# First attention layer of a four-layer graph network: whole-column softmax and sums, or column groups with a running maximum

### What does this kernel compute?

```python
def gat_layer(x, src, dst, W, a_s, a_d, b, concat):     # edges, then one self loop per node
    h = (x @ W).reshape(N, H, C)                        # H = 2 heads, C = 64
    alpha_s = jnp.einsum('nhc,hc->nh', h, a_s)
    alpha_d = jnp.einsum('nhc,hc->nh', h, a_d)
    logits = jax.nn.leaky_relu(alpha_s[src] + alpha_d[dst], 0.2)
    m = jax.ops.segment_max(logits, dst, num_segments=N)
    e = jnp.exp(logits - m[dst])
    s = jax.ops.segment_sum(e, dst, num_segments=N)
    a = e / s[dst]
    out = jax.ops.segment_sum(h[src] * a[:, :, None], dst, num_segments=N)
    ...
h = gat_layer(x, src, dst, W1, as1, ad1, b1, concat=True)    # the layer that changes
out = gat_layer(h, src, dst, W2, as2, ad2, b2, concat=False)
```

### What does the change do?

`att1` works in the four column groups of `GROUPS` (10, 8, 4 and 3 chunks), which lose their fifth member for the cosine stage too. As soon as the columns of a group are gathered, VectorE makes logits, a running maximum (a scan), the factors by which older sums shrink, and scans masses and features with these factors as multiplier; each scan starts from the last column of the group before. `merge_own` brings in the self loop and divides; ScalarE now makes the node's own part in each chunk, 16 small activations. All weighting is on VectorE; GpSimd only gathers. The carry between partitions is left out of the chunks: it concerns one segment per partition, the one that began in an earlier partition. Mixed rows are stored to a new table `ED` as well; after the last chunk one row per partition is fetched from it, mended with the carries, multiplied again and scattered over its row of `H2`. `first_ends` finds those places early. The order of the segments compares integers directly, without three copies to float.

```diff
-GROUPS = (0, 10, 18, 22, 24, 25)
+GROUPS = (0, 10, 18, 22, 25)
...
+        def running_softmax(dve, s, rows, at, n, sums, weigh):
+            a, b = (NC * c for c in groups[n])
+            c = slice(a, b)
+            for h in range(H):
+                done = dve.tensor_tensor(scales[:, 2 + h, c], rows[:, c, at + h], dens[h][:, c], ALU.add)
+            v.link(done)
+            for h in range(H):
+                done = dve.scalar_tensor_tensor(scales[:, 2 + h, c], scales[:, 2 + h, c], 0.2, scales[:, 2 + h, c], ALU.mult, ALU.max)
+            v.link(done)
+            for h in range(H):
+                done = dve.tensor_tensor_scan(peaks[:, h, a + 1:b + 1], pen_f[:, c], scales[:, 2 + h, c], peaks[:, h, a:a + 1], ALU.add, ALU.max)
+            v.link(done)
+            for h in range(H):
+                dve.tensor_tensor(scales[:, 2 + h, c], scales[:, 2 + h, c], peaks[:, h, a + 1:b + 1], ALU.subtract)
+                done = dve.tensor_tensor(scales[:, h, c], peaks[:, h, a:b], peaks[:, h, a + 1:b + 1], ALU.subtract)
+            v.link(done)
+            for h in range(H):
+                done = dve.scalar_tensor_tensor(scales[:, h, c], scales[:, h, c], 0.0, pen_f[:, c], ALU.min, ALU.add)
+            done.then_inc(s.args, 1)
+            dve.wait_ge(s.exps, 2 * n + 1)
+            for h in range(H):
+                done = dve.tensor_tensor_scan(masses[:, h, c], scales[:, h, c], scales[:, 2 + h, c], masses[:, h, a - 1:a] if a else 0.0, ALU.mult, ALU.add)
+            v.link(weigh(dve, c))
+            for h in range(H):
+                for f in range(D):
+                    done = dve.tensor_tensor_scan(sums[h][:, c, f], scales[:, h, c], sums[h][:, c, f], sums[h][:, a - 1, f:f + 1] if a else 0.0, ALU.mult, ALU.add)
+            v.link(done)
...
 # VectorE
-                attention_dve(dve, s1, xa, D + 1)
-                v.link(weigh1(dve, v, VECTOR_COLS))
-                dve.wait_ge(s_shared, 1)
                 sums = (xa[:, :, 0:D], vb)
+                for n, (start, end) in enumerate(groups):
+                    dve.wait_ge(s_got[n], got_done(n, 1))
+                    running_softmax(dve, s1, xa, D + 1, n, sums, weigh)
+                    merge_own(dve, s1, n, 1.0)
+                    for i in range(start, end):
+                        u, c, w = i % 2, slice(i * NC, i * NC + NC), slice((i - start) * NC, (i - start) * NC + NC)
+                        parts = (n_sq[u], n_in[u])
+                        for h in range(H):
+                            done = dve.tensor_tensor(parts[h][:, :, :], sums[h][:, c, :], wide(mixes[:, h, w]), ALU.mult)
+                        v.link(done)
+                        dve.wait_ge(s1.own, i + 1)
+                        for h in range(H):
+                            done = dve.tensor_tensor(e_dup[u][:, :, h, :], e_dup[u][:, :, h, :], parts[h][:, :, :], ALU.add)
+                        done.then_inc(s1.x, 1)
+                ends_in(dve, s1, sums)
+                dve.wait_ge(s_first, 16)
...
 # TensorE
+                for start, end in groups:
+                    for i in range(start, end):
+                        turn_chunk(i)                 # waits for s1.x of i
+                        if i > start:
+                            heads_chunk(i - 1)        # waits for turned_sb of i - 1 and row of i - 2
+                    heads_chunk(end - 1)
+                ends_pe(pe)
...
 # ScalarE
+                def own_chunk(i, start):
+                    u = i % 2
+                    act.wait_ge(s1.loaded[u], ROWS_DONE * (i // 2 + 1))
+                    if i >= 2:
+                        act.wait_ge(s1.turned, i - 1)
+                        act.wait_ge(s1.mixed[u], ROWS_DONE * (i // 2))
+                    for c in range(NC):
+                        w = (i - start) * NC + c
+                        for h in range(H):
+                            done = nc.scalar.activation(e_dup[u][:, c, h, :], r_x1[u][:, c, 0:D], ACT.Copy, scale=mixes[:, 2 + h, w:w + 1])
+                    done.then_inc(s1.own, 1)
+                for n, (start, end) in enumerate(groups):
+                    logits_act(act, s1, n)
+                    if n:
+                        turned_chunk(start - 1)
+                        row_chunk(start - 1)
+                    merged_act(act, s1, n)
+                    act.wait_ge(s1.args, 3 * n + 3)
+                    for i in range(start, end):
+                        own_chunk(i, start)
+                        if i > start:
+                            turned_chunk(i - 1)
+                            row_chunk(i - 1)
+                turned_chunk(ECH - 1)
+                row_chunk(ECH - 1)
+                ends_act(act, s1)
...
 # SyncE
+                for i in range(ECH):
+                    u = i % 2
+                    sp.wait_ge(s1.x, i + 1)
+                    rows_dma(sp, edge_rows(ED, i // 2, u, 2 * D), flat(e_dup[u][:, :, :, :].rearrange("p c h f -> p (c h f)")), s1.mixed[u])
+                    if i + U < ECH:
+                        load(i + U)
+                    sp.wait_ge(s1.row, i + 1)
+                    rows_dma(sp, edge_rows(H2[0:EDGES], i // 2, u, W2ROW), flat(r_h2[u][:, :, :]), s1.stored[u])
```

More of the change, by code:

```diff
@@ L155, in build @@
         r_x1 = [sb(f"r_x1{u}", [P, NC, W1ROW]) for u in range(U)]
-        x_t = [sb(f"x_t{u}", [D + 1, NC * P]) for u in range(U)]
+        both_x_t = sb("x_t", [128, U * NC * P])
+        x_t = [both_x_t[0:D + 1, u * NC * P:(u + 1) * NC * P] for u in range(U)]
         row_mean = sb("row_mean", [128, 1])
@@ L994, in order_dve, with first_ends @@
         def order_dve(dve):
-            dve.tensor_copy(key[:, :], key_i[:, :])
-            dve.tensor_copy(key_prev[:, :], prev_i[:, :])
-            v.link(dve.tensor_copy(key_next[:, :], next_i[:, :]))
             segments_dve(dve)
+        def first_ends(dve, place, tmp, at):
+            v.link(dve.tensor_tensor(first_end[:, :], reach_f[:, :], last[:, :], ALU.mult))
+            v.link(dve.tensor_tensor(tmp, first_end[:, :], place, ALU.mult))
+            dve.tensor_reduce(at[:, 0:1], tmp, AX, ALU.add)
+            v.link(dve.tensor_reduce(at[:, 1:2], first_end[:, :], AX, ALU.add))
+            dve.tensor_copy(first_i[:, :], at[:, 0:1])
+            v.link(dve.tensor_scalar(at[:, 1:2], at[:, 1:2], 1.0, -float(FAR), ALU.subtract, ALU.mult))
+            v.link(dve.tensor_tensor(at[:, 1:2], at[:, 0:1], at[:, 1:2], ALU.add))
+            dve.tensor_copy(first_scat_i[:, :], at[:, 1:2])
+            v.link(dve.tensor_scalar(pass_pen[:, :], reach_f[:, J - 1:J], 1.0, -LOW, ALU.subtract, ALU.mult))
         def last_only(dve, to, tmp):
             v.link(dve.tensor_scalar(tmp, more[:, :], float(FAR), None, ALU.mult))
-            v.link(dve.tensor_tensor(tmp, key[:, :], tmp, ALU.add))
+            v.link(dve.tensor_tensor(tmp, key_i[:, :], tmp, ALU.add))
             v.link(dve.tensor_copy(to, tmp))
@@ L1038, in _ @@
                 v.link(dve.tensor_copy(heads[1][:, :], norm_place[:, :, 1].bitcast(I32)))
+                first_ends(dve, heads[1][:, :], heads[0][:, :], carry_in)
                 over_segments(dve, "hold", [norm_d[:, :], heads[1][:, :]])
@@ L1196, in project_act, with got_done @@
             pairs(nc.scalar, ECH, body)
+        groups = list(zip(GROUPS, GROUPS[1:]))
+        s_got = [sem(f"s_got{n}") for n in range(len(groups))]
+        def got_done(n, passes):
+            return 16 * NC * (groups[n][1] - groups[n][0]) * passes
         s0 = phase("gate", "tanh_in tanh centred squares var dev x1 turned turned_sb terms row", "stored")
@@ L1324, in attention_pe @@
             over_segments_pe(pe, "sum", 2)
-        s1 = phase("att1", "gathered logits exps x turned turned_sb h2 row", "loaded stored")
+        s1 = phase("att1", "args exps own x turned turned_sb h2 row", "loaded mixed stored")
+        s_first = sem("s_first")
         xa, vb = rows_of(0, W1ROW), rows_of(J * W1ROW, D)
@@ L1348, in weigh3 @@
             return eng.tensor_tensor(xc[:, at, :], xc[:, at, :], wide(heads[0][:, at]), ALU.mult)
+        GCOLS = NC * max(end - start for start, end in groups)
+        scales = both_x_t[0:P, 0:4 * J].rearrange("p (k j) -> p k j", k=4)
+        mixes = both_x_t[0:P, 4 * J:4 * J + 4 * GCOLS].rearrange("p (k j) -> p k j", k=4)
+        peaks = both_x_t[0:P, 4 * J + 4 * GCOLS:6 * J + 4 * GCOLS + 2].rearrange("p (h j) -> p h j", h=H)
+        masses = both_x_t[0:P, 6 * J + 4 * GCOLS + 2:8 * J + 4 * GCOLS + 2].rearrange("p (h j) -> p h j", h=H)
@@ new lines, in build, with own_logits @@
+        pass_scaled = w1_t_diag[:, 0:P]
+        small = sb("small", [P, 32])
+        peak_in, peak_all, end_exp = small[:, 0:2], small[:, 2:4], small[:, 4:8]
+        first_peak, first_mass, mass_in = small[:, 8:10], small[:, 10:12], small[:, 12:14]
+        first_top, first_exp, first_sum, first_keep = small[:, 14:16], small[:, 16:20], small[:, 20:22], small[:, 22:26]
+        assert 8 * J + 4 * GCOLS + 2 <= U * NC * P
+        def own_logits(dve):
```

(126 more changed lines are left out.)

146 lines of the change are left out of this document (92 added, 54 removed).

### What does the profiler show before the change?

How to read it: one execution, slowest core, us unless ns; L and a number is a source line. 1 busy time by engine, 2 the same in 40 slices (tenths; PEclk the granted TensorE clock), 3 DMA queues, 4 the chain that set the end, 5 groups by cost and what they waited for, 6 DMA issues and landing times. The chain is left out here.

```text
span 4409.0 us, 34986 instructions
## 1 busy us (share of the span) xinstructions
PE 1412.7 (32%) x5413; PEld 1227.1 (28%) x5413; DVE 2464.0 (56%) x5060; ACT 960.3 (22%) x2420; POOL 2506.3 (57%) x2417
## 2 busy tenths in 40 slices
PE   2889267773240003644400000000000047336121
PEld 2888267763130002533200000000000036225121
DVE  5555166662878868762088853333884524354454
ACT  1555144442120001211100012222000025224110
POOL 6777777777007730027740047777027777777677
PEclk9555555555555555655555555555555557557555
DMA  2666244442011101224403345555000035445000
GB/s 79 190 190 189 75 125 141 137 135 75 22 44 34 27 8 39 88 71 114 122 0 96 99 120 153 149 152 152 10 5 20 20 90 169 123 115 150 17 18 18
DMA packets 247215, 394.76 MB, mean 90 GB/s; under 512 B 77573, under 2 KB 84983, under 8 KB 247163
## 3 DMA queue, kind: packets, MB, share of 16 engines
q1 hardware_dynamic: 170362, 322.94, 24.1%
q0 software_dynamic: 76800, 71.34, 8.0%
HBM read 185.11 MB, written 211.07 MB: 90 GB/s over the span
## 5 line engine op out<-in xcount | busy, mean ns | idle before, releaser
L784 PE MATMUL banks<-ident,cross_in 125*2 125x125 f32 (+3 forms) x26 | 10.5, 404 | 1845.1 <-DVE cross_in L807 1224.5
L570 PE MATMUL banks<-node_w,x_t 65*125 65x200 f32 x1600 | 551.2, 536 | 0.0
L784 PEld LDWEIGHTS banks<-ident,cross_in 125*2 125x2 f32 (+3 forms) x26 | 3.0, 116 | 1849.7 <-DVE cross_in L807 1227.6
L570 PEld LDWEIGHTS banks<-node_w,x_t 65*125 65x125 f32 x1600 | 514.6, 329 | 4.1
L225 POOL DMA_INDIRECT edge_rows<-x_rows,src_i x400 | 387.9, 970 | 138.4 <-issue 128.9
L225 POOL DMA_INDIRECT edge_rows<-h_rows,src_i x200 | 192.3, 961 | 397.7 <-POOLq L1350 333.5
L225 POOL DMA_INDIRECT edge_rows<-x_rows,key_i x200 | 195.0, 975 | 356.4 <-DMA norm_s<-sorted_pairs 295.8
L238 POOL DMA_INDIRECT x_rows<-r_x,src_scat_i x200 | 220.8, 1104 | 122.0 <-issue 62.4
L238 POOL DMA_INDIRECT out_dram<-n_out,scat_i x200 | 221.3, 1107 | 79.7 <-issue 62.0
L613 DVE TENSOR_REDUCE n_var<-n_sq 125x8 f32<-125x512 f32 x125 | 85.7, 686 | 308.3 <-ACT n_sq L627 308.2
L238 POOL DMA_INDIRECT norm_rows<-edge_rows,scat_i x200 | 211.8, 1059 | 65.0 <-issue 65.0
(11 more groups left out here) (331 smaller groups left out, 4805.2 us busy)
## 6 DMA issues: line engine op xcount, KB each, us to landing
h_rows<-r_h SPq DMA_DIRECT2D x125, 462.0 KB
x_rows<-r_x SPq DMA_DIRECT2D x125, 241.5 KB
x_rows<-r_x SPq DMA_DIRECT2D x125, 224.0 KB
r_x<-x_rows SPq DMA_DIRECT2D x125, 224.0 KB
x_rows<-n_out SPq DMA_DIRECT2D x125, 224.0 KB
n_in<-in_x_dram SPq DMA_DIRECT2D x100, 224.0 KB
n_c<-x_rows SPq DMA_DIRECT2D x100, 224.0 KB
out_dram<-n_out SPq DMA_DIRECT2D x100, 224.0 KB
```

The costliest lines, as they stand in the source:

```text
L570: done = pe.matmul(product[h][:, n // 2, n % 2, :], x_t[u][:, at:at + P], node_w[:, :], start=True, stop=True)
L784: pe.transpose(bank[0][0:cols, 0:rows], frm, ident[0:rows, 0:rows]).then_inc(s_tout, 1)
```

### What were the times without the change?

| | before |
|---|---|
| median of three runs | 4405.99 us |
| profiled execution, own time | 4410.77 us |
| its span | 4409.0 us |
| VectorE (DVE) busy | 2464.0 us (56%) |
| GpSimd (POOL) busy | 2506.3 us (57%) |
| TensorE (PE) busy | 1412.7 us (32%) |
| ScalarE (ACT) busy | 960.3 us (22%) |

### What was predicted before the run?

The prediction took the sort, then DVE's group work and a chunk loop chained across engines to bound the first layer: 1537.7 + 142 + 245 + 38 = 1963 us against 1943. With some 4 us more it predicted 4430 us, range 4395 to 4465.

### Did it help?

New time over old: 1.0179, so slower.

The kernel became slower, by 1.8%. Over ten runs each, the medians are 4495.35 us after and 4415.48 us before; the ratio is 1.0179 with a 95% interval of 1.0157 to 1.02. The forecast was 4430 us, range 4395 to 4465: the direction came true, the size did not.

A forecast was written before the change was run, and what follows sets the result against it.

The forecast's parts named there:

- own part: In each chunk of the loop, ScalarE makes the node's own part: estimated 2.2 us.
- round trip: In the first layer's chunk loop, steps follow one another: about 13 us a chunk, about 245 us for four loops.
- row copies: In each chunk of the loop, ScalarE copies rows out before the next own part: estimated 1.4 us.
- products: In each chunk of the loop, PE multiplies the chunk before: 5.94 us, read from a wait of ACT.
- turning: In each chunk of the loop, PE turns the chunk after DVE's add: 1.92 us.
- tail: Behind the last chunk, the carries, the fetched row and its scatter take about 38 us.
- group work: Before the four loops on DVE: scans 79 us, weighting 27, softmax and merge 36, together 142 us.
- 0.05 us fixed: In the group work, the fixed part of a scan's time, read from 0.468 us for 200 columns.
- 1537.7 us: In the first layer's stage, the time until which the sort's first part on DVE binds; the sum starts there.
- 4 us: Added to the kernel by first_ends and the coarser last group of the cosine stage: some 4 us.
- handover: End of the first layer's stage, where the terms sum to 1963 us against 1943, 20 us later.
- strongest way to the other side: In the chunk loops, own parts and products take 10.5 us a chunk: loops 195 us, kernel about 4380 us.

### Why the prediction had the right side and the wrong size

**The main cause.** The change made the first attention layer slower because its chunk loop became one round trip per chunk. ScalarE made the node's own part of chunk i+1 only behind the row copies of chunk i-1, these waited for TensorE's products, and the products stood behind the turning of chunk i, which needed the own part of chunk i. That is 14.4 us a chunk, with no engine busy for more than about half of it. With the same work, but the own part issued one chunk ahead and the stores in a fitting order, the chunks of the first loop came every 6.6 us on average, and not every 13.8. The kernel took 4361.6 us, against 4495.4 as changed and 4415.5 before (ratio to before 0.9879 and not 1.0179). With the own part back on VectorE, out of ScalarE's queue, and the stores in the order of the change, the period was 9.3 us and the kernel took 4401.9. The mean granted clock of the loop rose too, from 0.56 to 0.69; how much of the gain is its doing stays open. Measured against the kernel before, the stage lost 86 us: 48 in the chunk loop, 24 in the tail behind the last chunk and 14 in the group work. The expected gain, six VectorE operations a chunk fewer, is real in busy time and was turned into a wait of 11.9 us a chunk.

**The round trip was seen, and a term of it was too small.** The prediction laid out this very chain and gave 13 us a chunk and 245 us for the four loops; 14.4 us in most chunks and 276 us were measured. (Its 9.8 us a chunk before counted in what follows the last chunk; the loop itself took 9.1.) The mis-sized term is the own part: 2.2 us were an estimate with no row of such an instruction behind it, but its 16 activations of 64 columns, each with a scale per partition, took 3.94 us, 0.25 us each. The other terms held: turning 1.93 us (1.92 forecast), products 5.9 (5.9), row copies about 1.2 (1.4), adds 1.3 (1.5).

**The group work was the larger miss.** The forecast for softmax, weighting, scans and merge of the four groups was 142 us, 79 of them scans, and 182 us were measured. Two costs were put at nothing. First, scans that start from a column of the group before cost more than those that start from a constant. The scans took 105.4 us; with constants, 384 of them fell from 76.95 to 54.8 us and the kernel from 4495.4 to 4471.7 us. The feature scans in the rows of before all had a constant start, so the reading "0.05 us fixed" was near enough for them, 83 us with constant starts for 79 forecast, and was carried to another form. Second, from the second group on VectorE waited 7.1, 7.5 and 7.7 us for its first exponential, which ScalarE had in its queue behind row copies that waited for TensorE. This is the same mechanism as in the loop, and the prediction applied it to the loop alone. With the exponential moved ahead of them the waits were under 0.5 us and the kernel took 4477.3 us. The scans are 26 us of the miss, these waits 22 and the weighting 1, while the small steps took some 27 us and not 36.

**The tail's size came true, in part by luck.** Some 38 us were forecast for the carries, the fetched row and its scatter behind the last chunk, and 39.0 us were measured. With this mending of one row per partition left out, 22 us remained, so it adds 17 us. The rest is the drain of the last chunks' products and rows, which the forecast did not name; the kernel before had 14.8 us of that.

**Start and later stages.** The forecast started the group work at 1537.7 us, taken for the end of the sort's first part. Before, the sort ended at 1530.7 us and 7 us of own logits followed it; these now come ahead of the sort, and the group work began at 1531.5: 6 us were counted against the change by mistake. The 4 us charged for the early search of the mended rows and for the coarser last group of the cosine stage did not show: from the next stage's first gather to the end the profiled executions took 2461.5 us after and 2466.5 before. No run took these two apart from the copies to float that the change also removed.

**The sum.** The forecast 1963 us for the handover became 2029: 31 us from the loops, 40 from the group work, 1 from the tail, less 6 for the start. The strongest way to the other side, 10.5 us a chunk because small operations run denser, was the wrong doubt. The own part ran less densely than assumed, and the real way to the other side was the order of issue: at 6.6 us a chunk the same work took 54 us less than the kernel before.

### What carries over to other kernels?

When work moves from a busy engine to an idle one, write down the new period of the loop as a chain through each engine's program order, not as a sum of busy time. If an instruction that could run now stands in the queue behind one that waits for another engine, issue it one iteration ahead, and do the same for small one-off steps such as a group's exponential and for loads behind stores. Take durations from rows of the same form: a small activation with a scale per partition and a scan with a start operand from memory were both dearer than their nearest relatives in the trace.

### What did the runs show of the hardware that was not expected?

**The start operand of a scan.** A scan that took its start from a column in SBUF cost some 0.058 us more than one with a constant, at 64, 32 and 24 columns alike: with constant starts, 384 of them took 54.8 us in place of 76.95.

**Indirect DMAs of GpSimd under VectorE's work.** In GpSimd's timeline after, three gathers, which otherwise take 0.95 us, are as long as VectorE's two weightings (5.47 and 5.49 us) and its 128 scans (28.44 us), which run at the same time:

```profile
1535.98 5.63 POOL L227 DMA_INDIRECT edge_rows<-x_rows,src_i  x1 [0.31 <-issue]
1541.92 5.22 POOL L227 DMA_INDIRECT edge_rows<-x_rows,src_i  x1 [0.30 <-issue]
1547.44 28.17 POOL L227 DMA_INDIRECT edge_rows<-x_rows,src_i  x1 [0.30 <-issue]
```

The gathering ended over 30 us later for it. Here that cost nothing, since the second group, whose rows were long in, began at 1699 us. A kernel whose next group waits for its rows would pay it. The sort's `tensor_tensor` operations of 0.29 us just before had left most gathers at 0.95 us.

The Trainium skill, SBUF — State Buffer, section "Who interferes with whom", says that a VectorE instruction with two SBUF inputs contends with a GpSimd instruction that reads SBUF. It also infers that `tensor_tensor` leaves the making of a DMA's descriptors alone, as that needs the write interface. This trace agrees that they can contend and differs from the inference: both weightings are `tensor_tensor` operations on two SBUF operands, and a gather stood as long as each of them. The measurement decides. With the own part one chunk ahead it was the same, 6.12, 5.22 and 28.16 us, but no run varied what held the gathers, so the mechanism is not shown.

**The recorded clock.** Without the mending and without the store of mixed rows, the same first loop reads as follows (window, its length, busy us and instructions of TensorE, its weight loads, VectorE, ScalarE and GpSimd, then PEclk, DMA share, GB/s):

```profile
1580.00:1700.00 120.00, 62.37 (x224) 46.34 (x224) 23.78 (x38) 54.77 (x216) 21.40 (x23) 0.86 0.22 63
```

PEclk is 0.86 where the change as made has 0.56, and yet TensorE's 224 instructions take 62.37 us and not fewer than 59.28, and the usual period is 14.4 us in both. From 1616 to 1622 us the reading is 1.00, and yet six products took 1.68 us there. In that run the recorded clock says nothing about the pace. With the own part one chunk ahead, at 0.69, it does: the products themselves ran at 0.94 us for six in places. Which of the two a clock reading is can be told only beside the durations, and the cause stayed open.
